# SyncE fetches one gather's rows in seven blocks instead of four, and the last block's end is split by tile

### What is the reference?

```python
emb_cat = cat_t2[fidx, cat_feats]                 # 26 features, 64 wide, 12500 rows each
emb_cont = cont_t2[None] * cont_feats[:, :, None] # 13 features
E = jnp.concatenate([emb_cat, emb_cont], axis=1)
fm = first_order + 0.5 * jnp.sum(jnp.sum(E, 1)**2 - jnp.sum(E * E, 1), 1)
h = relu(batchnorm(E.reshape(2048, -1) @ W1 + b1))    # 2496 -> 1024, over the batch
h = relu(batchnorm(h @ W2 + b2))                      # -> 512
p = sigmoid(bias + fm + h @ W3 + b3);  return [1 - p, p]
```

### Which lines change?

One gather (pair 9 now, not 12) is left out on GpSimd in every block but the first; SyncE fetches its rows into two buffers in turn, and loads the continuous features a block ahead. In the last block, transposes lie inside the products of the pair before, and the last pair is transposed, copied and multiplied tile by tile. VectorE takes the statistics of chunk 1 before the norm of part 0. In the second layer the low products follow one step behind the high ones.

```diff
-COPY_AT = KT - 2
-ROWS_K, ROWS_J, ROWS_HALF = KT - 1, BT - 1, 1
+ROWS_K, ROWS_J, ROWS_HALF = 9, BT - 1, 1
+COPY_AT = ROWS_K - 1
-    row_sb = place("row_sb", [P, ROW], f32)
+    row_sb = place("row_sb", [P, 2, ROW], f32)
...
-            def fetch_rows(i, last=False):
+            def fetch_rows(i, t, first=False, last=False):
                 for r0 in range(0, P, ROWS_READ):
-                    if r0 == CONT_AT[0]:
-                        cont_load(2 * i + 1)
+                    if r0 == CONT_AT[0] and first:
+                        cont_load(2 * i + t)
                     if r0 == CONT_AT[1] and not last:
-                        cont_load(2 * i + 2)
+                        cont_load(2 * i + t + 1)
...
-                        sp.dma_start(row_sb[p:p + 1, :], table[ds(row, 1), :]).then_inc(rows_landed, 16)
+                        sp.dma_start(row_sb[p:p + 1, t, :], table[ds(row, 1), :]).then_inc(rows_landed[t], 16)
-            fetch_rows(0)
+            fetch_rows(0, 1, first=True)
             with sp.Fori(1, BLOCKS // 2 - 1) as i:
+                sp.wait_ge(rows_copied, 2 * i)
+                fetch_rows(i, 0)
                 sp.wait_ge(rows_copied, 2 * i + 1)
-                fetch_rows(i)
+                fetch_rows(i, 1)
...
             gather(0, AHEAD_FIRST)
-            gather(1, AHEAD, True)
-            with pool.Fori(1, BLOCKS // 2) as i:
-                gather(2 * i, AHEAD)
-                gather(2 * i + 1, AHEAD, True)
+            with pool.Fori(1, BLOCKS - 1) as b:
+                gather(b, AHEAD, True)
+            gather(BLOCKS - 1, AHEAD, True, True)
...
+            def last_x_copy(j):
+                act.wait_ge(transposed, (BLOCKS + 1) * KT + j)
+                cols = slice(j * P, (j + 1) * P)
+                nc.scalar.activation(x_sb[:, KT - 1, cols], tp[(KT - 1) % TP][:, cols], ACT.Copy).then_inc(x_ready, 1)
...
+            last_x_copy(0)
             act.wait_ge(eps_ready, 1)
             nc.scalar.activation(warm[:, :], eps[:, :], ACT.Sqrt)
+            last_x_copy(1)
...
             last_stats(0)
             mean1(0)
+            last_stats(1)
             norm1(0)
-            last_stats(1)
...
-            def multiply(b, k):
+            def multiply(b, k, then=None):
                 x_wait(b, k)
                 for c in range(C1):
+                    if then is not None and c == C1 - 2:
+                        transpose(b, then)
+                    product(k, c)
...
+            def last_products():
+                b, k = BLOCKS - 1, KT - 1
+                tile = [slice(j * P, (j + 1) * P) for j in range(BT)]
+                x_wait(b, k - 1)
+                for c in range(C1):
+                    if c == C1 // 2:
+                        last_transpose(0)
+                    product(k - 1, c)
+                last_transpose(1)
+                for c in (0, C1 - 1, 1, 2):
+                    product(k, c, False, tile[0])
+                pe.wait_ge(x_ready, x_done(b, k) + 1)
+                for c in range(C1):
+                    if 3 <= c < C1 - 1:
+                        product(k, c, False, tile[0])
...
+                    done = product(k, c, True, tile[1])
...
-            for k in range(LEAD, KT):
+            for k in range(LEAD, CAUGHT_UP):
                 transpose(b, k)
-                behind = LEAD if k < ONE_AHEAD else 1 if k < CAUGHT_UP else 0
+                behind = LEAD if k < ONE_AHEAD else 1
                 for i in range(done, k + 1 - behind):
                     multiply(b, i)
                 done = k + 1 - behind
+            for k in range(done, KT - 2):
+                multiply(b, k, k + 1)
+            last_products()
...
+                high_products(0)
+                for k in range(1, C1):
+                    high_products(k)
+                    low_products(k - 1)
+                low_products(C1 - 1)
```

More of the change, by code:

```diff
@@ L132, in build @@
     out_shift = place("out_shift", [P, 1], f32)
-    rows_idx = h1[0:1, C1 - BLOCKS // 2:, BATCH - P:].bitcast(i32)
+    rows_idx = h1[0:1, C1 - BLOCKS // 2:, BATCH - BC:].bitcast(i32)
     raw = h1[:, :, :].rearrange("p c (s n) -> p (c s) n", n=H1)
@@ L164, in build @@
         gathered = [sem(f"gathered{k}") for k in range(KT)]
+        last_rows = sem("last_rows")
         slot_open = sem("slot_open")
-        rows_in, rows_step, rows_landed = sem("rows_in"), sem("rows_step"), sem("rows_landed")
-        rows_copied, rows_gathered = sem("rows_copied"), sem("rows_gathered")
+        rows_in, rows_step, rows_copied, rows_gathered = (
+            sem("rows_in"), sem("rows_step"), sem("rows_copied"), sem("rows_gathered"))
+        rows_landed = [sem(f"rows_landed{t}") for t in range(2)]
         m_done, m_ready = sem("m_done"), sem("m_ready")
@@ L235, in cont_load @@
                 sp.dma_start(cont_sb[0:CONT, :], cont_t[:, ds(b * BC, BC)]).then_inc(cont_in, 16)
-            def fetch_rows(i, last=False):
+            def fetch_rows(i, t, first=False, last=False):
                 for r0 in range(0, P, ROWS_READ):
-                    if r0 == CONT_AT[0]:
-                        cont_load(2 * i + 1)
+                    if r0 == CONT_AT[0] and first:
+                        cont_load(2 * i + t)
                     if r0 == CONT_AT[1] and not last:
-                        cont_load(2 * i + 2)
+                        cont_load(2 * i + t + 1)
                     _, rows = nc.values_load_multi_w_load_instructions(
-                        rows_idx[0:1, ds(i, 1), r0:r0 + ROWS_READ].rearrange("p a n -> p (a n)"),
+                        rows_idx[0:1, ds(i, 1), t * P + r0:t * P + r0 + ROWS_READ].rearrange("p a n -> p (a n)"),
                         engines=(mybir.EngineType.SP,), min_val=0, max_val=CAT * VOCAB - 1,
@@ L250, in fetch_rows @@
                         p = r0 + j
-                        sp.dma_start(row_sb[p:p + 1, :], table[ds(row, 1), :]).then_inc(rows_landed, 16)
+                        sp.dma_start(row_sb[p:p + 1, t, :], table[ds(row, 1), :]).then_inc(rows_landed[t], 16)
             sp.wait_ge(rows_step, ROWS_STEPS)
-            fetch_rows(0)
+            fetch_rows(0, 1, first=True)
             with sp.Fori(1, BLOCKS // 2 - 1) as i:
+                sp.wait_ge(rows_copied, 2 * i)
+                fetch_rows(i, 0)
                 sp.wait_ge(rows_copied, 2 * i + 1)
-                fetch_rows(i)
+                fetch_rows(i, 1)
             i = BLOCKS // 2 - 1
+            sp.wait_ge(rows_copied, 2 * i)
+            fetch_rows(i, 0)
             sp.wait_ge(rows_copied, 2 * i + 1)
-            fetch_rows(i, True)
+            fetch_rows(i, 1, last=True)
             for k in range(C1):
@@ L276, in _, with gather @@
                                     base=0, pattern=[[-1, P]], channel_multiplier=1).then_inc(ident_made, 1)
-            def gather(b, ahead, rows_elsewhere=False):
+            def gather(b, ahead, rows_elsewhere=False, last=False):
                 for k in range(KT):
@@ L292, in gather @@
                                 continue
+                            landed = rows_gathered if held else gathered[k]
+                            if last and k == KT - 1 and j == BT - 1:
+                                landed = last_rows
                             nc.gpsimd.indirect_dma_start(
@@ L295, in gather @@
                                 in_offset=bass.IndirectOffsetOnAxis(ap=idx_now[:, j, f:f + 1], axis=0),
-                            ).then_inc(rows_gathered if held else gathered[k], 16)
+                            ).then_inc(landed, 16)
             gather(0, AHEAD_FIRST)
-            gather(1, AHEAD, True)
-            with pool.Fori(1, BLOCKS // 2) as i:
-                gather(2 * i, AHEAD)
-                gather(2 * i + 1, AHEAD, True)
+            with pool.Fori(1, BLOCKS - 1) as b:
+                gather(b, AHEAD, True)
+            gather(BLOCKS - 1, AHEAD, True, True)
         @block.scalar
@@ L327, in x_copy, with square @@
                 nc.scalar.activation(x_sb[:, k, :], tp[k % TP], ACT.Copy).then_inc(x_ready, 1)
-            def square(b, k):
-                act.wait_ge(gathered[k], 16 * (2 * BT - (k == ROWS_K)) * (b + 1))
+            def last_x_copy(j):
+                act.wait_ge(transposed, (BLOCKS + 1) * KT + j)
+                cols = slice(j * P, (j + 1) * P)
+                nc.scalar.activation(x_sb[:, KT - 1, cols], tp[(KT - 1) % TP][:, cols], ACT.Copy).then_inc(x_ready, 1)
+            def square(b, k, last=False):
+                if last:
+                    act.wait_ge(last_rows, 16 * BT)
+                    act.wait_ge(gathered[k], 16 * (2 * BT * (b + 1) - BT))
+                else:
+                    act.wait_ge(gathered[k], 16 * (2 * BT - (k == ROWS_K)) * (b + 1))
                 if k == ROWS_K:
@@ L377, in _ @@
             b = BLOCKS - 1
-            for k in range(LEAD, KT):
+            for k in range(LEAD, KT - 1):
                 x_copy(b, k)
@@ L452, in _ @@
             for k in range(ADDED_EARLY, KT):
```

(70 more changed lines are left out.)

### What does the profiler show before the change?

The page is one execution under the profiler, slowest core; times in us unless marked ns, Lnnn a source line. Parts: engine busy times, 40 slices in busy tenths (PEclk is TensorE's granted clock), DMA queues, the critical chain, the costliest instruction groups (busy, mean ns, idle before and its releaser), DMA issues.

```text
span 627.2 us, 9951 instructions
## 1 busy us (share of the span) xinstructions
PE 566.4 (90%) x2534; PEld 455.3 (73%) x2534; DVE 151.4 (24%) x473; ACT 213.3 (34%) x682; POOL 390.0 (62%) x419
## 2 busy tenths in 40 slices
PE   5999898789977997899789978997899999999998
PEld 1488686678866886787668766886678877888886
DVE  3111131113011211220004111320032214754265
ACT  1223142223222322232223222232223415998575
POOL 5777777777777777777777777777777771000000
PEclk9789999998999889999989899989998999999999
DMA  8963334323332333234323432344273430000000
GB/s 258 337 149 29 27 28 27 26 28 28 28 29 26 28 28 28 27 28 28 28 26 27 28 26 28 27 28 28 28 161 28 28 27 7 1 2 0 1 0 2
DMA packets 19061, 26.94 MB, mean 43 GB/s; under 512 B 8663, under 2 KB 8915, under 8 KB 19028
## 3 DMA queue, kind: packets, MB, share of 16 engines
q0 software_dynamic: 13184, 13.74, 28.2%
q1 hardware_dynamic: 5520, 12.79, 6.0%
q10 hardware_dynamic: 324, 0.07, 0.1%
HBM read 26.56 MB, written 0.02 MB: 42 GB/s over the span
## 4 chain that ended last, share of the span: by engine, by line
PE 45%; DMA 20%; issue 15%; POOL 14%; ACT 3%; DVE 2%; ACTq 0%; POOLq 0%; SPq 0%; DVEq 0%
PE bank L823 23%; DMA emb<-in_table,idx_now 20%; PE bank L898 14%; POOL emb L293 14%; PE bank L795 2%; PE bank L866 2%; PE bank L814 2%; ACT junk L336 2%; DMA h<-in_w 1%; PE bank L856 1%; ACT h L464 0%; PE bank L857 0%; ACT x_sb L327 0%; DVE idx_now L521 0%; DVE bank L553 0%
## 5 line engine op out<-in xcount | busy, mean ns | idle before, releaser
L293 POOL DMA_INDIRECT emb<-in_table,idx_now x412 | 389.2, 945 | 128.7 <-issue 115.6
L823 PE MATMUL bank<-x_sb,w_sb 128*128 128x256 f32 x1664 | 391.6, 391 | 2.4 <-ACT x_sb L327 2.4
L823 PEld LDWEIGHTS bank<-x_sb,w_sb 128*128 128x128 f32 x1664 | 320.3, 197 | 46.5 <-ACT x_sb L327 3.6
L336 ACT ACTIVATE junk<-emb 128x128 bf16<-128x128 f32 x208 | 64.2, 309 | 235.7 <-DMA emb<-in_table,idx_now 207.2
L553 DVE TENSOR_TENSOR bank<-emb,bank 128x260 f32<-128x260 f32 x91 | 39.3, 432 | 314.0 <-DMA emb<-in_table,idx_now 293.8
L814 PE MATMUL bank<-ident,emb 128*128 128x128 f32 x208 | 44.3, 296 | 47.7 <-DMA emb<-in_table,idx_now 43.6
L814 PEld LDWEIGHTS bank<-ident,emb 128*128 128x128 f32 x208 | 24.3, 143 | 74.7 <-DMA emb<-in_table,idx_now 61.4
L327 ACT ACTIVATE x_sb<-bank 128x256 f32<-128x256 f32 x104 | 38.5, 370 | 77.6 <-PE bank L814 77.4
L898 PE MATMUL bank<-hhi,w2hi 128*128 128x512 f32 x128 | 50.8, 397 | 0.0
L898 PE MATMUL bank<-hhi,w2lo 128*128 128x512 f32 x128 | 50.4, 394 | 0.0
L898 PE MATMUL bank<-hlo,w2hi 128*128 128x512 f32 x128 | 39.0, 396 | 0.3 <-DVE hlo L690 0.3
(11 more groups left out here) (88 smaller groups left out, 175.1 us busy)
## 6 DMA issues: line engine op xcount, KB each, us to landing
row_sb<-in_table SPq DMA_DIRECT2D x512, 0.3 KB
w_sb<-in_w SPq DMA_DIRECT2D x13, 512.0 KB, 20.1
emb<-in_table,idx_now POOLq DMA_INDIRECT x412, 3.3
h<-in_w SPq DMA_DIRECT2D x6, 512.0 KB, 7.4
w2raw<-in_w SPq DMA_DIRECT2D x8, 256.0 KB
h<-in_w SPq DMA_DIRECT2D x1, 256.0 KB, 13.1
idx_all<-in_cat SPq DMA_DIRECT2D x1, 182.0 KB, 2.9
cont_sb<-in_cont_t SPq DMA_DIRECT2D x8, 13.0 KB
```

What stands on the lines that cost most here:

```text
L293: nc.gpsimd.indirect_dma_start(out=emb[:, j, at:at + ROW], out_offset=None, in_=table, in_offset=bass.IndirectOffsetOnAxis(ap=idx_now[:, j ...
L336: nc.scalar.activation(junk[:, :], emb[:, j, k * PAIR + 1:k * PAIR + 1 + P], ACT.Square, accum_out=esq[:, ds(b * BT + j, 1), k]).then_inc( ...
L823: return nc.tensor.matmul(acc[c], w1_sb[:, k, c * P:(c + 1) * P], x_sb[:, k, :], start=False, stop=stop, skip_group_check=True)
```

### How long did it take before?

| | before |
|---|---|
| time, median of 3 runs | 630.31 us (630.18 to 631.44) |
| profiled execution: time / span | 629.29 / 627.2 us |
| mean granted TensorE clock | 0.965 |
| busy: TensorE (PE) | 566.4 us, 90% |
| busy: GpSimd (POOL) | 390.0 us, 62% |
| busy: ScalarE (ACT) / VectorE (DVE) | 213.3 / 151.4 us |
| the chain that ended last | PE 45%, DMA 20%, issue 15%, POOL 14% |

### What was expected?

The prediction took GpSimd's back-to-back gathers, 1.25 us apart, to set the pace through the eight batch blocks. Its sum was 630.31 - 3.75 (gathers) - 1.3 (tail) - 0.3 (second layer) = 625.0 us, range 623.4 to 626.9.

### What happened to the run time?

Slower: a run takes 2.4% more time than it did.

| | before | after |
|---|---|---|
| time, median of 8 runs | 630.3 us | 645.81 us |
| ratio, 95% interval | | 1.024 (1.0229 to 1.0251) |
| profiled execution: time / span | 629.29 / 627.2 us | 646.86 / 644.8 us |
| mean granted TensorE clock | 0.965 | 0.95 |

The account below looks back on a forecast made before the run.

Parts of the forecast that it names:

- it should fit, with two buffers to hide it: SyncE's row fetch: 128 rows per block at 225 ns an issue, 29 us plus index loads, against a 64 us block.
- The way to slower that the prediction named: SyncE's per-block fetch comes late in seven blocks, about 1 us each, for 632 us; slower by over 0.2%: 0.04.
- Three gathers less, 3.75 us: GpSimd in blocks 2, 4 and 6: one held gather less each, 3 x 1.25 = 3.75 us, all on the path.
- The end of the kernel, 1.3 + 0.3 us: Tail after the last gather saves 1.3 us; second layer's low products one step later save some 0.3 us.
- the 519.4 that was forecast: Last block's end: first statistics start near 519.4 us instead of 524.55, 5.1 us earlier, 1.3 of it the tail's own.
- TensorE keeps up with the last rows: Last block: TensorE keeps up, since transposes inside the products save it the copy wait of 0.7 us a pair.

### Why was the prediction wrong?

The prediction was 625.0 us (623.4 to 626.9) with a chance of 0.93 for faster; the kernel took 645.81 us, and before 630.3.

**Main cause.** The loads of W2 stand behind the last block's row fetch in SyncE's queue, and with a fetch for every block that queue has no slack: W2 was issued at 495.8 us instead of 459.2. ScalarE converts W2 between its copies of `x_sb`, so it stood for 29.84 us, and TensorE for 19.15 us. With W2 moved ahead of the last fetch, and nothing else changed, the kernel took 625.24 us, against 629.64 for the kernel before measured beside it: the place of W2 is worth (645.81 - 630.3) + (629.64 - 625.24) = 19.9 us. The kernel before, with W2's loads held back some 40 us by 80 row loads that nothing reads, took 653.5 us against 630.53.

**The step that failed: "it should fit, with two buffers to hide it".** The prediction held that SyncE could fetch 128 rows in every block within the block's 64 us. It costed a row at its issue alone, 225 ns, which makes 29 us for 128 rows, and put no number on "its index loads on top". The step from one row load to the next was 0.41 us, 16 rows with their index load took 7.83 us, and a run of 128 rows 62.5 us: about the block itself. The trace of before had it, as SyncE's timeline there (start, duration, what):

```profile
410.96 0.32 SPq L235 DMA_DIRECT2D cont_sb<-in_cont_t  x1
412.72 46.41 SPq L251 DMA_DIRECT2D row_sb<-in_table  x96
459.18 4.01 SPq L262 DMA_DIRECT2D w2raw<-in_w  x8
```

96 rows in 46.41 us are 0.48 us each with their index loads, twice the issue; and the next thing in that queue is W2. The sum had no term for what stands behind the fetch. The two buffers did their part: VectorE's copies waited 1.4 us in all for rows. A solid issuing queue as a limit of its own is described in the Trainium skill, "Perfetto Trace Analysis", section "What 'DMA-bound' means": the sequencer of the issuing engine can be the bound while data movement is not. The trace agrees as to the limit: SyncE's queue was 47% of the chain after, while the busy share of the DMA engines in mid-kernel (70 to 420 us) stayed at 0.35 to 0.38 (0.36 to 0.37 before). The queue was not solid with slices, though: they fill about 16 x 0.225 + 1.23 = 4.8 of the 7.83 us of 16 rows.

**The way to slower that the prediction named had the right engine and the wrong victim.** It let SyncE's rows come late to the seven blocks that use them, at about 1 us each, for 632 us. In the changed kernel two of VectorE's seven copies waited for rows, 1.4 us together; the work behind the rows paid, in one piece.

**Three gathers less, 3.75 us: about right.** The kernel with the new last block alone took 628.75 us; with the extra fetches too, and W2 in time, 625.24: 3.5 us for the three gathers. A gather still took 1.23 us in the changed kernel.

**The end of the kernel, 1.3 + 0.3 us: right in direction, its size not settled.** The new end alone gained 0.9 us (629.64 to 628.75), with an interval of 0.6 to 1.8 us, which holds the 1.6 that were forecast. In its trace the stretch from the last gather to the first statistics shrank by 1.0 us, not 1.3. From the second layer's first product to the end it took 99.3 us against 99.75, so that part was about as forecast. That the forecast sum, 625.0, agrees with the 625.24 us of the kernel with W2 moved does not make each term exact: in that kernel's profiled execution the first statistics started at 522.15 us, not at the 519.4 that was forecast. They came 6.1 us after the start of the last gather (516.02 us), no sooner than before (6.05 us): TensorE transposed the last rows only 4.7 us after that start, against 3.5 us in the kernel with the new end alone. The prediction's step that TensorE keeps up with the last rows did not hold in this trace.

### What carries over to other kernels?

Before an engine's queue is given more work, read from the trace how long a repeated group takes from start to start (not the duration of one issue), how much the queue waits now, and what is issued behind the new work; that last item moves by whatever doesn't fit. A load that a later stage needs goes ahead of a long run of small loads, above all if its consumer stands in an engine's fixed order among work that the critical path needs. And when a change is slower, put the delayed item back alone: here it showed that the idea was good for 0.7% and its order cost 3.2%.

### What did the runs show of the hardware?

In the changed kernel a row load of 0.3 KB from a register's address cost SyncE 0.41 us from start to start with 0.225 us shown as issue, and 1.23 us were spent on each load of 16 indices.

The stall cost TensorE more than its wait. In the changed kernel's table by stretches (first columns length and PE busy; after POOL's come the granted clock, DMA share and GB/s):

```profile
460.00:485.00 25.00, 25.00 (x107) 20.70 (x106) 4.55 (x14) 5.39 (x19) 18.90 (x21) 0.86 0.40 29
486.00:505.00 19.00, 0.13 (x2) 0.00 (x0) 0.02 (x1) 0.68 (x2) 5.68 (x6) 0.63 0.51 124
505.00:512.00 7.00, 6.72 (x18) 5.38 (x19) 3.09 (x6) 2.92 (x12) 0.00 (x0) 0.54 0.00 0
512.00:516.00 4.00, 4.00 (x22) 3.51 (x21) 1.03 (x2) 1.67 (x7) 2.34 (x3) 1.00 0.12 8
```

TensorE was busy throughout from 460 to 485 us, at a granted clock of 0.86. While it stood still the clock was 0.63 on average, and in the 7 us after it was 0.54, close to the lower level of 1.2 GHz: the first 16 products took 6.71 us, the next 16 at 1.00 (2.4 GHz) 3.62 us, and 3.62 / 0.54 is 6.70. That is 3.1 us on top of the wait of 19.15. The Trainium skill, "TensorE: Matmul & The Clock Gate", section "What's actually happening", names these two levels, the lower one for an idle array; the trace agrees.
